# Weight slots of a transformer block's MLP loaded singly and in pairs

## Chip, core and metric

The kernel runs on one core of a Trainium2 chip. The metric is the device time of one execution in microseconds (us). The matrix engine is called PE here (PEld is its weight load), the vector engine DVE, the scalar engine ACT, the general engine POOL; SP is the engine whose queue issues nearly all transfers (DMAs).

## What is computed

A block of attention and MLP on 64 sequences of 128 tokens with 512 features, all in float32. The attention part comes first; the change lies in the MLP, with hidden width 2048:

```python
x = x_in + (out @ proj_w + proj_b)
x_in = x
h = film(rmsnorm(x, norm2_w), cond, film2_w, film2_b)
h = jax.nn.gelu(h @ mlp_w1 + mlp_b1, approximate=False) @ mlp_w2 + mlp_b2
return x_in + h
```

## The kernel before

**Stages.** The attention part works through 16 groups of 512 tokens. While it runs, the MLP's weights are combined and split into a high and a low part each, and stored to DRAM scratch as 56 "slots" for the first matrix (`wu`) and 56 for the second (`wd`). A slot is 128 partitions by 2 KB, 256 KB in all. The MLP then works through 8 pairs (`PAIRS`) of groups, 1024 tokens each. Each pair is a 2x2 block product with seven sub-products P1 to P7 in place of eight: the **up phase** (56 slots of `wu`, function `up`), then the **down phase** (56 slots of `wd`, function `down`). Each slot costs six matmuls of 128x512 on PE. All 112 slots are fetched again from DRAM for each pair, so 896 loads in all.

**The ring.** The slots go through a ring of eight buffers in SBUF (`ring`, `RING = 8`). Slots are counted by a running number w over all pairs; slot w of the stream lies in buffer w mod 8. SP runs through `load_slot(w)` in order. Its wait is on `slot_done`, which PE raises by one at the end of each slot: `sp.wait_ge(slot_done, w - RING + 1)`, that is, until the slot that used the buffer before is done. Each buffer has a semaphore of its own, `slot_loaded[w % RING]`, on which PE waits ahead of the slot's first matmul (`pe.wait_ge(slot_loaded[w % RING], 16 * (w // RING + 1))` in `up`).

**What else stands in SP's queue.** SP issues in the order of the program and waits in that order. In a pair's up phase, between the slot loads, come loads of the next pair's input (`load_hn_part`, ahead of slots 0, 2, 4 and 6), stores of the last pair's output (`store_out`, behind slots 7, 9 and 13), and the norm's round trip: behind slot 23, `norm2_to_row(p + 1)` stores the reciprocal norms of the next 1024 tokens to DRAM (`rs2_scratch`, the profile's rs_scratch, L348). The values lie one to a partition and column, so that 1024 single values of 4 bytes are written:

```python
sp.dma_start(rs2[m].rearrange("(b p) -> p b", p=P), rstd2[:],
             allow_slow_non_contiguous=True).then_inc(rstd2_stored, 16)
```

Behind slot 28, `load_norm2_row(p + 1)` (L353) waits until this store has landed, and reads the values back as a row for all partitions. The last pair has no next one, so there are seven such round trips beside the slots, one in each of pairs 0 to 6. (An eighth, for pair 0's own norm, lies in the attention part.) In the down phase come the loads of the residual (`xres`, behind slots 24, 26, 28 and 30).

Lines that the prediction names: L362 is the load of a slot, L647 the matmuls of `up`, L667 and L675 those of `down`, L348 and L353 the store and the reading back of the norms.

Of the kernel before, what the change touches and what calls it, by code (L numbers as in the profile page):

```python
# [20 lines left out]
F32 = mybir.dt.float32  # L21
F32R = mybir.dt.float32r
# [4 lines left out]
P = 128  # L27
# [9 lines left out]
RING = 8  # L37
# [36 lines left out]
def stream(p, phase, i):  # L74

    return 2 * SLOTS * p + SLOTS * phase + i


def cond_block_kernel(nc, x, xT, cols, condT, wqT, wkT, wvT, wp, f1w, f2w, w1, w2, outT, x2T, wu, wd, rs, rs2):
# [22 lines left out]
    with ExitStack() as ctx:  # L102
        def at(kb, name, shape, dt=F32):
            return nc.alloc_sbuf_tensor_at(name, shape, dt, offset=SBUF_BASE + int(kb * 1024))

        def sem(name):
            return ctx.enter_context(nc.semaphore(name))

        def sems(name, n):
            return [sem(f"{name}{i}") for i in range(n)]  # L110


        ring = [at(2 * r, f"ring{r}", [P, 2, 2, P], F32R) for r in range(RING)]
        x11, x12, x21, x22 = (at(16 + 16 * i, n, [P, HALF, TOK]) for i, n in enumerate(("x11", "x12", "x21", "x22")))
        stage_hi = [at(80 + 8 * r, f"stage_hi{r}", [P, 2, TOK], F32R) for r in range(2)]
        stage_lo = [at(84 + 8 * r, f"stage_lo{r}", [P, 2, TOK], F32R) for r in range(2)]
# [38 lines left out]
        h = [at(152, "h0", [P, KD, TOK]), at(48, "h1", [P, KD, TOK])]  # L155
# [68 lines left out]
        def x2_halves(n):  # L224

            return 32 * (n // 3 + 1)
# [31 lines left out]
        hn_scaled, mod_dve, mod_act, mixed, op_hi_done, op_lo_done = (  # L258
            sem(n) for n in ("hn_scaled", "mod_dve", "mod_act", "mixed", "op_hi_done", "op_lo_done"))

        slot_loaded, slot_done = sems("slot_loaded", RING), sem("slot_done")
        up_p1_copied, up_u2, up_v, up_c22, up_c21, up_c12 = (
            sem("up_" + n) for n in ("p1_copied", "u2", "v", "c22", "c21", "c12"))
        gelu11, gelu12, gelu21, gelu22 = (sem(n) for n in ("gelu11", "gelu12", "gelu21", "gelu22"))
# [18 lines left out]
        def _(sp):  # L283
# [68 lines left out]
                sp.wait_ge(rstd2_stored, 16 * m + 16)  # L352
                sp.dma_start(norm2_row[:], rs2[m:m + 1, :].broadcast_to([P, PAIR])).then_inc(row2_loaded, 16)  # L353

            def load_slot(w):
                i = w % SLOTS
                if w == 0:
                    sp.wait_ge(op_lo_done, 3)
                if w >= RING:
                    sp.wait_ge(slot_done, w - RING + 1)  # L360
                src = wu if (w // SLOTS) % 2 == 0 else wd
                sp.dma_start(ring[w % RING][:].bitcast(F32).rearrange("p t h c -> p (t h c)"),  # L362
                             src[i]).then_inc(slot_loaded[w % RING], 16)


            sp.dma_start(vecs[:], cols).then_inc(loaded["vecs"], 16)
# [22 lines left out]
            for n in range(GROUPS):  # L389
                if n == 0:  # L390
                    sp.wait_ge(prod_full[KD - 1], 2)
                    load_xT(2)
                else:
                    store_x2(n - 1, 1)
                    if n + 2 <= LAST:
                        sp.wait_ge(x2_stored[(n - 1) % 3], x2_halves(n - 1))
                        load_xT(n + 2)
                    if n - 1 < CHUNKS:
                        store_w_chunk(n - 1)
                if n < CHUNKS:  # L400
                    load_w_src(n)
                if n == CHUNKS:
                    load_hn(0)
                if n == 12:
                    norm2_to_row(0)
                    load_norm2_row(0)
                if n + 3 <= LAST:
                    load_x_tok(n + 3)
                if n + 2 <= LAST:
                    norm1_to_row(n + 2)  # L410
                    load_norm1_row(n + 2)
                if n == LAST:
                    for w in range(RING):
                        load_slot(w)
                    load_hn(1)
                store_x2(n, 0)
            store_x2(LAST, 1)
# [7 lines left out]

            for p in range(PAIRS):
                for i in range(SLOTS):
                    if p > 0 or i >= RING:
                        load_slot(stream(p, 0, i))
                    if p > 0:  # L430
                        if i in (1, 3, 5) and p < PAIRS - 1:
                            load_hn_part(p + 1, (i + 1) // 2)
                        if i == 7:
                            store_out(p - 1, 1, 0, down_c21, p)
                        if i == 9:
                            store_out(p - 1, 0, 0, down_c11, p)
                        if i == 13:
                            store_out(p - 1, 0, 1, down_c12, p)
                    if p < PAIRS - 1:
                        if i == 23:  # L440
                            norm2_to_row(p + 1)
                        if i == 28:
                            load_norm2_row(p + 1)
                for i in range(SLOTS):
                    load_slot(stream(p, 1, i))
                    if i == 24:
                        if p < PAIRS - 1:
                            sp.wait_ge(op_lo_done, 7 * (p + 1) + 3)
                        wait_used(sp, stored, 64 * p)
                        for n in (2 * p, 2 * p + 1) if p > 0 else (0, 1, LAST - 1, LAST):  # L450
                            sp.wait_ge(x2_stored[n % 3], x2_halves(n))
                    if i in (24, 26, 28, 30):
                        k = (i - 24) // 2
                        sp.dma_start(xres[:, k, :], x2T_chunks[:, k, PAIR * p:PAIR * p + PAIR]).then_inc(xres_loaded[k], 16)
                    if i == 54:
                        store_out(p, 1, 1, down_c22, p + 1)
                    if i == 55 and p + 2 < PAIRS:
                        hn_free(p + 2)
                        load_hn_part(p + 2, 0)
# [82 lines left out]
        def _(pe):  # L542
# [86 lines left out]
            def up(p, jj, q):  # L629
                s, w = jj % 2, stream(p, 0, 7 * jj + UP_ORDER.index(q))  # L630
                if jj == 0:
                    pe.wait_ge(op_lo_done, 7 * p + SPLIT_ORDER.index(q) + 1)
                if q in FRESH:
                    if jj < 2 and p > 0:
                        pe.wait_ge({"P1": down_c11, "P6": down_u2, "P7": down_c21, "P5": down_c12}[q], p)
                    elif jj >= 2:
                        pe.wait_ge({"P1": gelu11, "P6": up_u2, "P7": up_c21, "P5": up_c12}[q], HALF * p + jj - 1)
                    if q == "P1" and jj == 2 and p < PAIRS - 1:
                        pe.wait_ge(stat_read, p + 2)
                else:  # L640
                    pe.wait_ge({"P2": up_p1_copied, "P4": up_v, "P3": up_c22}[q], HALF * p + jj + 1)
                pe.wait_ge(slot_loaded[w % RING], 16 * (w // RING + 1))
                a, to = ring[w % RING], bank(q, s)
                steps = [t for kt in range(2) for t in split3(a[:, kt, 0, :], a[:, kt, 1, :],
                                                              op_hi[q][:, kt, :], op_lo[q][:, kt, :])]
                for t, (wt, b) in enumerate(steps):
                    mm = pe.matmul(to, wt, b, start=q in FRESH and t == 0, stop=t == len(steps) - 1,  # L647
                                   skip_group_check=True)
                mm.then_inc(slot_done, 1)

            def down(p, q, ss):
                i = DOWN_ORDER.index(q)
                st = 28 * p + 4 * i + ss
                w = stream(p, 1, HALF * i + 2 * ss)
                r = st % 2
                if ss == 0:
                    if q in FRESH:
                        pe.wait_ge({"P1": gelu11, "P5": up_c12, "P6": up_u2, "P7": up_c21}[q], HALF * p + HALF)
                    else:
                        pe.wait_ge({"P2": down_p1_copied, "P4": down_v, "P3": down_c22}[q], p + 1)  # L660
                pe.wait_ge(hi_done, st + 1)
                for e in range(2):
                    pe.wait_ge(slot_loaded[(w + e) % RING], 16 * ((w + e) // RING + 1))
                    a = ring[(w + e) % RING]
                    for dt in range(2):
                        for part in range(2):
                            mm = pe.matmul(bank(q, dt), a[:, dt, part, :], stage_hi[r][:, e, :],  # L667
                                           start=q in FRESH and ss == 0 and e == 0 and part == 0, stop=False,
                                           skip_group_check=True)
                mm.then_inc(hi_used, 1)  # L670
                pe.wait_ge(lo_done, st + 1)
                for e in range(2):
                    a = ring[(w + e) % RING]
                    for dt in range(2):
                        mm = pe.matmul(bank(q, dt), a[:, dt, 0, :], stage_lo[r][:, e, :], start=False,  # L675
                                       stop=ss == 3 and e == 1, skip_group_check=True)
                    mm.then_inc(slot_done, 1)
# [614 lines left out]
```

## Time and profile before

| | |
|---|---|
| median of three runs | 1958.31 us (1956.57 to 1962.69) |
| the profiled execution | 1959.42 us, its span from the first to the last instruction 1957.5 us |
| mean granted clock of PE | 0.958 of full speed |
| MLP | from about 692 us to the end |
| PE busy | 1810.6 us (92%) |
| slot loads | 448 + 448 of 256.0 KB, median 3.2 and 2.8 us from issue to landing |
| store of 1024 norms (4 KB) | 8 times, median 12.1 us to landing |

The profile counts time from the first instruction. "Idle before" an instruction is how long its engine stood still, with what ended the wait. A transfer's time goes from its issue to its landing, the moment its semaphore is complete. PE's granted clock is a share of full speed: 1.00 is 2.4 GHz, 0.50 is 1.2 GHz.

### The profile page before, as it was taken

To read this page: it belongs to the slowest core of one execution; us is meant where nothing else is said; L and a number is where in the kernel's file an instruction comes from. 1 tells how busy PE (TensorE), PEld (TensorE's weight loads), DVE (VectorE), ACT (ScalarE), POOL (GpSimd) and SP (SyncE) were. 2 spreads that over 40 slices of the span, in tenths; PEclk is the share of its full clock that TensorE was granted. 3 is DMA by queue.
4 is the path that set the end of the run, shared out by engine and by line. 5 is a ranking of instruction groups with operands and counts; after the bars stand their busy time and mean duration, and the time that the engine had idled before them with its cause. 6 is when DMAs were issued, how large, how long until landed. Compare 5 with 4: busy or idle time off the path is not lost.

```text
span 1957.5 us, 23417 instructions
## 1 busy us (share of the span) xinstructions
PE 1810.6 (92%) x8606; PEld 1517.7 (78%) x8606; DVE 1162.4 (59%) x1551; ACT 864.3 (44%) x1450; POOL 179.5 (9%) x202
## 2 busy tenths in 40 slices
PE   6998777666899999999999999999999999999999
PEld 5886566555688878887887887887888788788887
DVE  2443222222555646865875884884786697587466
ACT  3433222222535435543553553653554454354344
POOL 0224443331000000000000000000000000000000
PEclk7898888888999999999999999999999999999999
DMA  7444444445433257686787678677677677777766
GB/s 223 135 167 167 167 166 167 167 167 188 140 109 91 77 180 218 236 274 179 233 278 190 203 267 235 189 244 247 207 236 262 206 232 279 192 229 232 205 213 210
DMA packets 219072, 391.87 MB, mean 200 GB/s; under 512 B 36176, under 2 KB 40272, under 8 KB 218960
## 3 DMA queue, kind: packets, MB, share of 16 engines
q1 hardware_dynamic: 218288, 390.11, 62.7%
q8 instruction: 70, 1.15, 0.3%
q14 instruction: 42, 0.34, 0.1%
q10 hardware_dynamic: 672, 0.26, 0.1%
HBM read 327.32 MB, written 62.98 MB: 199 GB/s over the span
## 4 chain that ended last, share of the span: by engine, by line
PE 73%; DMA 17%; POOL 4%; SPq 4%; ACT 1%; issue 1%; DVE 0%; POOLq 0%; DVEq 0%; ACTq 0%
PE psum L647 28%; PE psum L667 21%; PE psum L675 10%; PE psum L545 7%; DMA ring<-wu_scratch 4%; DMA rs_scratch<-rstd 4%; DMA w_src<-w_dram 4%; DMA x2T_scratch<-xT_in 2%; SPq L326 2%; PE psum L617 1%; POOL w_out L519 1%; PE psum L581 1%; PE psum L582 1%; PE psum L586 1%; DMA wp_sb<-wp_dram 1%; PE psum L561 1%
## 5 line engine op out<-in xcount | busy, mean ns | idle before, releaser
L647 PE MATMUL psum<-op_hi_P,ring 128*128 128x512 f32 x1792 | 558.0, 393 | 17.3 <-DMA ring<-wu_scratch 17.2
L667 PE MATMUL psum<-stage_hi,ring 128*128 128x512 f32 x1792 | 442.5, 389 | 0.0
L647 PEld LDWEIGHTS psum<-op_hi_P,ring 128*128 128x128 f32 x1792 | 337.5, 189 | 90.9 <-issue 21.6
L667 PEld LDWEIGHTS psum<-stage_hi,ring 128*128 128x128 f32 x1792 | 336.4, 188 | 69.7
L647 PE MATMUL psum<-op_lo_P,ring 128*128 128x512 f32 x896 | 350.6, 391 | 0.0
L828 ACT CAST stage_hi<-x 128x1024 fp32r<-128x1024 f32 x224 | 235.4, 1054 | 235.2 <-PE psum L667 223.1
L1156 DVE TENSOR_TENSOR stage_lo<-x,stage_hi 128x1024 fp32r<-128x1024 f32 x224 | 273.5, 1224 | 72.3 <-ACT stage_hi L828 72.1
L812 ACT ACTIVATE x<-x,vecs 128x512 f32<-128x512 f32 x192 | 138.1, 723 | 329.8 <-DVE x L1143 329.7
L675 PE MATMUL psum<-stage_lo,ring 128*128 128x512 f32 x896 | 239.5, 389 | 0.0
L647 PEld LDWEIGHTS psum<-op_lo_P,ring 128*128 128x128 f32 x896 | 169.4, 189 | 36.0
L675 PEld LDWEIGHTS psum<-stage_lo,ring 128*128 128x128 f32 x896 | 168.2, 188 | 35.0
L969 DVE SCALAR_TENSOR_TENSOR h<-xT_in,norm_row 128x512 f32<-128x512 f32 x64 | 39.9, 686 | 187.5 <-DMA norm_row<-rs_scratch 187.5
L1143 DVE TENSOR_TENSOR x<-psum,u 128x512 f32<-128x512 f32 x128 | 85.7, 688 | 89.4 <-PE psum L647 89.4
L783 ACT ACTIVATE g<-psum,wk_bq 128x512 f32<-128x512 f32 x64 | 44.1, 689 | 187.3 <-PE psum L586 187.2
L770 ACT ACTIVATE h<-h,film 128x128 f32<-128x128 f32 x128 | 51.0, 481 | 166.3 <-DVE h L969 166.3
L1162 DVE TENSOR_TENSOR x<-x,x 128x1024 f32<-128x1024 f32 x96 | 117.0, 1219 | 0.0
L581 PE MATMUL psum<-h_hi,qk_hi 128*128 128x512 f32 x256 | 111.7, 436 | 0.1
L608 PE MATMUL psum<-ident,probs 128*128 128x128 f32 x64 | 13.7, 353 | 106.0 <-DVE probs L1114 106.0
L582 PE MATMUL psum<-h_hi,qk_lo 128*128 128x512 f32 x256 | 106.7, 417 | 0.0
L545 PE MATMUL psum<-vp_hi,h_hi 128*128 128x512 f32 x256 | 101.2, 395 | 0.0
L545 PE MATMUL psum<-vp_lo,h_hi 128*128 128x512 f32 x256 | 99.7, 390 | 0.0
L545 PE MATMUL psum<-vp_hi,h_lo 128*128 128x512 f32 x256 | 99.7, 389 | 0.0
(140 smaller groups left out, 2174.7 us busy)
## 6 DMA issues: line engine op xcount, KB each, us to landing
ring<-wu_scratch SPq DMA_DIRECT2D x448, 256.0 KB, 3.2
ring<-wd_scratch SPq DMA_DIRECT2D x448, 256.0 KB, 2.8
x_tok<-x_dram SPq DMA_DIRECT2D x16, 1024.0 KB, 11.6
xT_in<-xT_dram SPq DMA_DIRECT2D x16, 1024.0 KB, 6.6
x2T_scratch<-xT_in SPq DMA_DIRECT2D x32, 512.0 KB, 5.1
hn<-x2T_scratch SPq DMA_DIRECT2D x32, 512.0 KB, 6.4
xres<-x2T_scratch SPq DMA_DIRECT2D x32, 512.0 KB, 5.3
out_dram<-xres SPq DMA_DIRECT2D x32, 512.0 KB, 4.9
```

The costliest lines, as they stand in the source:

```text
L545: mm = pe.matmul(bank_ap, a, b, start=t == 0, stop=t == len(steps) - 1)
L581: pe.matmul(gv[j], qk_hi[:, k, tokens(j)], h_hi[p][:, k, :], start=k == 0, stop=False)
L582: pe.matmul(gv[j], qk_lo[:, k, tokens(j)], h_hi[p][:, k, :], start=False, stop=False)
L647: mm = pe.matmul(to, wt, b, start=q in FRESH and t == 0, stop=t == len(steps) - 1, skip_group_check=True)
L667: mm = pe.matmul(bank(q, dt), a[:, dt, part, :], stage_hi[r][:, e, :], start=q in FRESH and ss == 0 and e == 0 and part == 0, stop=False, ...
L675: mm = pe.matmul(bank(q, dt), a[:, dt, 0, :], stage_lo[r][:, e, :], start=False, stop=ss == 3 and e == 1, skip_group_check=True)
L770: last = nc.scalar.activation(at_b, at_b, ACT.Identity, bias=film1[:, KD + k, c:c + 1], scale=film1[:, k, c:c + 1])
L812: nc.scalar.activation(into[:, jj, :], source, ACT.Gelu, bias=col("b1")[:, tile:tile + 1]).then_inc(sem_done, 1)
L828: nc.scalar.copy(stage_hi[st % 2][:], down_source[q][:, 2 * ss:2 * ss + 2, :]).then_inc(hi_done, 1)
L1143: dve.tensor_tensor(into, bank(q, s), other[:, s, :], ALU.add).then_inc(sem_done, 1)
L1156: dve.tensor_tensor(stage_lo[st % 2][:], down_source[DOWN_ORDER[i]][:, 2 * ss:2 * ss + 2, :], stage_hi[st % 2][:].bitcast(F32), ALU.subtra ...
L1162: dve.tensor_tensor(into[:, at_s, :], a[:, at_s, :], b[:, at_s, :], ALU.subtract).then_inc(sem_done, 1)
```

## The change

Two neighbouring slots are loaded by one transfer of 512 KB into a double buffer; there are four double buffers where there were eight single ones, on the same bytes of SBUF. `load_slots(w)` is called for even w alone. Its wait is for the later of the two slots that used the buffers before, `w - RING + 2` in place of `w - RING + 1`. There is one semaphore for each double buffer. The order of the slots, their bytes and PE's matmuls are the same.

```diff
-        ring = [at(2 * r, f"ring{r}", [P, 2, 2, P], F32R) for r in range(RING)]
+        ring_pair = [at(4 * r, f"ring{r}", [P, 2, 2, 2, P], F32R) for r in range(RING // 2)]
+        ring = [ring_pair[r // 2][:, r % 2] for r in range(RING)]
...
-            def load_slot(w):
+            def load_slots(w):
                 i = w % SLOTS
                 if w == 0:
                     sp.wait_ge(op_lo_done, 3)
                 if w >= RING:
-                    sp.wait_ge(slot_done, w - RING + 1)
+                    sp.wait_ge(slot_done, w - RING + 2)
                 src = wu if (w // SLOTS) % 2 == 0 else wd
-                sp.dma_start(ring[w % RING][:].bitcast(F32).rearrange("p t h c -> p (t h c)"),
-                             src[i]).then_inc(slot_loaded[w % RING], 16)
+                r = w % RING // 2
+                sp.dma_start(ring_pair[r][:].bitcast(F32).rearrange("p s t h c -> p s (t h c)"),
+                             src[i:i + 2].rearrange("s p n -> p s n")).then_inc(slots_loaded[r], 16)
...
-                    if p > 0 or i >= RING:
-                        load_slot(stream(p, 0, i))
+                    if i % 2 == 0 and (p > 0 or i >= RING):
+                        load_slots(stream(p, 0, i))
...
-                pe.wait_ge(slot_loaded[w % RING], 16 * (w // RING + 1))
+                pe.wait_ge(slots_loaded[w % RING // 2], 16 * (w // RING + 1))
...
+                pe.wait_ge(slots_loaded[w % RING // 2], 16 * (w // RING + 1))
                 for e in range(2):
-                    pe.wait_ge(slot_loaded[(w + e) % RING], 16 * ((w + e) // RING + 1))
```

SP's queue around the norms' store in the up phase of pair 1, before (slots 22 to 29 and the round trip; `ring6` is the buffer, 128x512 the elements):

```order
L362 DMA ring6_55<-wu_scratch 128x512 [waits slot_done]
L362 DMA ring7_56<-wu_scratch 128x512 [waits slot_done]
L348 DMA rs2_scratch<-rstd2_109 128x8x1 [waits rstd2_done]
L362 DMA ring0_49<-wu_scratch 128x512 [waits slot_done]
L362 DMA ring1_50<-wu_scratch 128x512 [waits slot_done]
L362 DMA ring2_51<-wu_scratch 128x512 [waits slot_done]
L362 DMA ring3_52<-wu_scratch 128x512 [waits slot_done]
L362 DMA ring4_53<-wu_scratch 128x512 [waits slot_done]
L353 DMA norm2_row_88<-rs2_scratch 128x1024 [waits rstd2_stored]
L362 DMA ring5_54<-wu_scratch 128x512 [waits slot_done]
```

And now (the pair 22 and 23, the store, the pairs 24 to 29, the reading back, the pair 30 and 31):

```order
L365 DMA ring3_52<-wu_scratch 128x2x512 [waits slot_done]
L349 DMA rs2_scratch<-rstd2_105 128x8x1 [waits rstd2_done]
L365 DMA ring0_49<-wu_scratch 128x2x512 [waits slot_done]
L365 DMA ring1_50<-wu_scratch 128x2x512 [waits slot_done]
L365 DMA ring2_51<-wu_scratch 128x2x512 [waits slot_done]
L354 DMA norm2_row_84<-rs2_scratch 128x1024 [waits rstd2_stored]
L365 DMA ring3_52<-wu_scratch 128x2x512 [waits slot_done]
```

The store stands behind slot 23 as before, and slot 24 is the first behind it as before; slot 24 now comes in one transfer with slot 25, and slot 29 has moved ahead of the reading back.

PE in the up phase at slots 24 to 26, before (an up phase takes its sub-products in the order P1, P6, P7, P5, P2, P4, P3; slot 24 is a P5, slot 25 a P2):

```order
L647 MATMUL psum<-op_hi_P5_71,ring0_49 128x512 [waits slot_loaded0,up_c12]
L647 MATMUL psum<-op_hi_P5_71,ring0_49 128x512
L647 MATMUL psum<-op_lo_P5_78,ring0_49 128x512
L647 MATMUL psum<-op_hi_P5_71,ring0_49 128x512 x2
L647 MATMUL psum<-op_lo_P5_78,ring0_49 128x512
L647 MATMUL psum<-op_hi_P2_72,ring1_50 128x512 [waits slot_loaded1,up_p1_copied]
...
L647 MATMUL psum<-op_hi_P4_68,ring2_51 128x512 [waits slot_loaded2,up_v]
```

And now:

```order
L651 MATMUL psum<-op_hi_P5_67,ring0_49 128x512 [waits slots_loaded0,up_c12]
L651 MATMUL psum<-op_hi_P5_67,ring0_49 128x512
L651 MATMUL psum<-op_lo_P5_74,ring0_49 128x512
L651 MATMUL psum<-op_hi_P5_67,ring0_49 128x512 x2
L651 MATMUL psum<-op_lo_P5_74,ring0_49 128x512
L651 MATMUL psum<-op_hi_P2_68,ring0_49 128x512 [waits slots_loaded0,up_p1_copied]
...
L651 MATMUL psum<-op_hi_P4_64,ring1_50 128x512 [waits slots_loaded1,up_v]
```

No matmul has moved. Slot 24 waited for its own transfer; now it waits for the semaphore of the transfer that brings slot 25 too.

## Rows read from the trace of the kernel before

**Rows 1.** The page: busy us, share of the span and instructions by engine.

```profile
PE 1810.6 (92%) x8606; PEld 1517.7 (78%) x8606; DVE 1162.4 (59%) x1551; ACT 864.3 (44%) x1450; POOL 179.5 (9%) x202
```

**Rows 2.** Waits, PE's and SP's: us in total, times, longest us.

```profile
PE psum L647 <- DMA ring<-wu_scratch: 17.2, 9, 3.8
...
SPq L353 <- DMA rs_scratch<-rstd: 47.8, 8, 12.0
```

**Rows 3.** Timeline of SP's queue, pair 1: start us, length us, what.

```profile
870.97 7.61 SPq L362 DMA_DIRECT2D ring<-wu_scratch  x5
878.62 0.43 SPq L348 DMA_DIRECT2D rs_scratch<-rstd  x1
879.61 5.76 SPq L362 DMA_DIRECT2D ring<-wu_scratch  x5
889.97 0.32 SPq L353 DMA_DIRECT2D norm_row<-rs_scratch  x1
890.34 13.79 SPq L362 DMA_DIRECT2D ring<-wu_scratch  x9
```

**Rows 4.** Line L348 in the MLP, its seven stores.

```profile
L348 SPq DMA_DIRECT2D rs_scratch<-rstd x7: 433/433/434, 720.0 to 1667.8; - x7
...
DMA to landing us min/median/max: 10.6/11.9/13.0
```

**Rows 5.** Timeline of PE: restarts after waits for slots, [idle before].

```profile
732.74 0.70 PE L647 MATMUL psum<-op_hi_P,ring 128*128 128x512 f32 x2 [2.22 <-DMA ring<-wu_scratch]
...
892.93 0.77 PE L647 MATMUL psum<-op_hi_P,ring 128*128 128x512 f32 x1 [3.83 <-DMA ring<-wu_scratch]
...
1052.31 0.70 PE L647 MATMUL psum<-op_hi_P,ring 128*128 128x512 f32 x2 [2.53 <-DMA ring<-wu_scratch]
...
1365.88 0.76 PE L647 MATMUL psum<-op_hi_P,ring 128*128 128x512 f32 x1 [2.84 <-DMA ring<-wu_scratch]
...
1522.78 0.47 PE L647 MATMUL psum<-op_hi_P,ring 128*128 128x512 f32 x1 [0.93 <-DMA ring<-wu_scratch]
...
1525.22 0.70 PE L647 MATMUL psum<-op_hi_P,ring 128*128 128x512 f32 x2 [0.81 <-DMA ring<-wu_scratch]
...
1680.49 0.70 PE L647 MATMUL psum<-op_hi_P,ring 128*128 128x512 f32 x2 [2.20 <-DMA ring<-wu_scratch]
```

**Rows 6.** The load of slot 25 in pairs 0, 1, 6: issue, time to landing.

```profile
L362 SPq DMA_DIRECT2D ring<-wu_scratch x1: 319/319/319, 722.4 to 722.4; - x1
...
DMA to landing us min/median/max: 12.0/12.0/12.0
...
L362 SPq DMA_DIRECT2D ring<-wu_scratch x1: 319/319/319, 881.0 to 881.0; - x1
...
DMA to landing us min/median/max: 12.5/12.5/12.5
...
L362 SPq DMA_DIRECT2D ring<-wu_scratch x1: 320/320/320, 1670.2 to 1670.2; - x1
...
DMA to landing us min/median/max: 11.9/11.9/11.9
```

**Rows 7.** Stretches behind four waits: us, engines' busy (instructions), granted clock, DMA.

```profile
734.30:737.60 3.30, 3.11 (x8) 2.48 (x8) 1.29 (x2) 0.81 (x2) 0.00 (x0) 0.50 1.04 385
891.30:898.00 6.70, 5.07 (x12) 4.04 (x13) 1.29 (x2) 0.72 (x1) 0.00 (x0) 0.50 0.94 359
1052.20:1055.60 3.40, 3.29 (x14) 2.54 (x15) 1.29 (x2) 0.82 (x2) 0.00 (x0) 1.00 0.97 364
1365.70:1369.10 3.40, 3.22 (x8) 2.57 (x9) 0.28 (x1) 0.00 (x0) 0.00 (x0) 0.50 1.04 343
```

**Rows 8.** Chain of waits in pair 3's up phase; slot loads at 900:940, then 846:868.

```profile
1172.42 16.32 PE psum L647 x72
...
ring<-wu_scratch SPq DMA_DIRECT2D x22, 256.0 KB, 2.8
...
ring<-wu_scratch SPq DMA_DIRECT2D x17, 256.0 KB, 6.7
```

## What was predicted before the run

> **What bounds the kernel now.** The page first: PE is busy 92% of the span [rows 1], so only what makes PE stand still, or slows it, moves the end. In the MLP an up phase runs at a steady beat: 72 matmuls, that is 12 slots, in 16.32 us [rows 8], 1.36 us a slot. No load can shorten that. The view of waits then says where PE stood still for a slot: nine times, 17.2 us in all, always for `wu`, never for `wd` [rows 2]. This is the only wait that the change can touch.
>
> The timelines tell why. In pair 1 SP issues the norms' store at 878.62, and slot 24 behind it at 879.61 [rows 3]. SP's next instruction that waits for the store starts at 889.97 [rows 3], so the store took 11.3 us; the seven stores took 10.6 to 13.0, median 11.9 [rows 4]. Slot 25, issued at 881.0, took 12.5 us, so it landed at 893.5 [rows 6]; loads in a quiet stretch take 2.8 [rows 8]. PE restarted on slot 24 at 892.93 after standing still for 3.83 us [rows 5]. So what is issued behind the store lands behind the store, and the ring of eight slots holds out for 9.5 us (seven slots of 1.36) against some 12 to 13. It happens once in each of pairs 0 to 6; rows 5 show pairs 0, 1, 2, 4, 5 (twice there, for slots 24 and 25) and 6. SP's own wait (47.8 us, [rows 2]) is not the cause: slots 24 to 28 were issued ahead of it.
>
> A second loss follows the wait: the granted clock. It was 0.50 (1.2 GHz) behind the waits of 2.22 us in pair 0, 3.83 in pair 1 and 2.84 in pair 4, and 1.00 (2.4 GHz) behind the 2.53 of pair 2 [rows 5, 7]. In 3.4 us at the low level 8 matmuls ran, at the high level 14 [rows 7], so 3.4 us at half speed cost 1.7 us. Pair 1 had twice as long at the low level (6.7 us) and the others 3.3 to 3.4 [rows 7], so four times 1.7, 6.8 us, are lost before.
>
> **The change part by part.**
>
> *Issues and semaphores.* 448 issues on SP go away, and one wait per stage on PE. SP's issues lie beside PE's work, and PE waits for no slot outside the nine places: 0 us. If that cover were gone, an issue of 0.32 us [rows 6] would stand in front of each slot of 1.36, which still fits.
>
> *The later issue of even slots.* An even slot is now issued when slot w-7 is done, not w-8, so 6 slots or 8.2 us ahead of its use, where there were 9.5. No row shows a ring load of 512 KB. Its time lies between the 2.8 of a quiet load and the 6.7 of loads among the input and output transfers at a pair's start [rows 8]; both are under 8.2. I take 0 us here, with one place kept open (third rival). In the down phase two slots take 2.72 us together, the lead is the same 8.2, and PE never waits there now.
>
> *The store's place.* The pair (22, 23) waits for the same count as slot 23 alone did (23-7 = 22-6 = 16), so the store goes out at the same moment, and slot 24 is behind it as before. But 512 KB stand directly ahead of the store where there were 256 KB. When the queue drains, two slots land about 0.7 us apart (pair 1: PE restarts on slot 24 at 892.93, about 0.1 after its landing, and slot 25 lands at 893.5 [rows 5, 6]). So the store may land 0 to 0.7 us later: over seven, 0 to 4.9. I take the middle, **2.5 us**, since a part of slot 22 was still under way before too.
>
> *The semaphore that slots 24 and 25 share.* This is the main term. PE may start slot 24 only when slot 25 has landed as well. Slot 25's landing less PE's restart on slot 24: pair 0 722.4 + 12.0 - 732.74 = 1.7; pair 1 0.6; pair 6 1670.2 + 11.9 - 1680.49 = 1.6 [rows 5, 6]; in pair 5 PE's second restart at 1525.22 puts it at 2.3 or 2.4 [rows 5]; pairs 2, 3 and 4, read in the same way, 1.4, 1.1, 0.9. Sum of seven 9.6; with the 0.1 from landing to restart in each, 10.4. What PE had waited for slot 25 on its own in pairs 0 and 5 (0.2 and 0.81 [rows 5]) is in it already and goes off: **9.4 us**. The slots behind do not add a second wait: in pair 1's chain the loads drain at 0.7 us a slot against PE's 1.36. The bounds: 0, if both halves land when slot 24 does now, and 10.4.
>
> The Trainium skill speaks against me here: "DMA: Bandwidth & Descriptors", section "Bandwidth", has a fixed part of about 2 us in every transfer and asks for large ones. By its fit, as an estimate, the two halves would be 0.6 us apart at each of the seven places, some 4 us in place of 9.4, and the forecast 5 us lower; the 0.6 of pair 1 agrees, the 1.7, 2.3 and 1.6 of pairs 0, 5 and 6 do not, and there the row decides.
>
> *The clock behind longer waits.* The seven waits were 2.2, 3.8, 2.5, 1.7, 2.8, 0.9 and 2.2 (pair 3's 1.7 is what is left of the nine's 17.2). With the two terms above they become about 4.3, 4.8, 4.4, 3.2, 4.2, 3.7 and 4.2. All are above 2.84; of the two that long before, both cost the clock, and the longest cost it twice over [rows 5, 7]. I take one stretch of 1.7 us in each pair and a second one in two: nine in place of four, **8.5 us**. The bounds are no more than now (0), and two in every pair (14 in place of 4, 17).
>
> *The reading back.* Slots 28 and 29 go ahead of SP's wait together, since slot 21 ends (about 886.4) before the store lands. The row read back is issued at the landing as before; slots 30 and 31 follow it with some 8 us until they are used. 0 us.
>
> **Sum.** 9.4 + 2.5 + 8.5 = 20.4 us. The profiled execution's own time is 1959.4, so 1979.8; the median of the runs lies 1.1 us below it, which gives 1978.7, and I say **1978 us**.
>
> **The rivals.**
>
> *First: the larger transfer is the cheaper one, no change.* Both halves land when slot 24 does now and the store isn't held up. Then PE restarts at the same moments, the two waits for slot 25 (1.0 us) go, the clock falls as often as now: 1957 us. For it: pair 1's two slots were only 0.6 us apart, and the data is the same. Against it: the 1.7, 2.3 and 1.6 of the other pairs, in which half the bytes of the pair were still missing when slot 24 had come.
>
> *Second: the store lands sooner, faster.* Slots 24 and 25 now come into the queue 1.4 us later for slot 24, and fewer transfers stand around the store. From a landing of about 8.5 us on (11.9 now, and the fastest of the seven still 10.6 [rows 4]) seven waits of 4 us on average shrink to about half a us, and the clock holds: 17.2 - 4 and 6.8 gained, 20 us: 1938. It decides in its favour from about 10.2 us, where waits and stretches stand as they do now. Against it: all seven took 10.6 or more, and the same bytes stand behind the store.
>
> *Third: the pair's start waits as well, slower still.* At the start of an up phase, where input and output transfers lie between the slots, a load takes 6.7 us [rows 8]; the lead is 8.2. If 512 KB take 2 us more there, the six starts of pairs 1 to 6 wait about 0.5 to 1.5 us each: another 3 to 9 us, 1981 to 1987. For it: the lead is left with 1.5 us. Against it: the queue carries the same bytes in the same order there, so that the pair should land when its odd slot lands now.
>
> **How the numbers follow.** The forecast has 0.70, the third rival 0.11, the first 0.14, the second 0.05. The median of this kernel tells about 0.3%, 5.9 us, from no change. The forecast's own range runs from 9.4 alone (1968) to 10.4 + 4.9 + 17 (1990). The first rival and the second hold 0.19 together; the range of 8 in 10 reaches down to where the shared semaphore costs half of what I take and the clock nothing more, 1963, and up to 1989. Faster by over 0.3%: 0.05; within it: 0.14; slower by over 0.3%: 0.81.
>
> **What would show it.** In the profile after: PE's wait for `wu` slots in seven places in place of nine, of 3 to 5 us each and 26 to 31 us in sum (17.2 before); the store's landing 0 to 0.7 us longer than 11.9 in the median; granted clock 0.50 behind most of the seven restarts; 1.36 us a slot everywhere else, and no wait for `wd`. I am wrong if the seven waits don't grow (first rival), if the store takes under 10.5 us (second), or if PE waits for a slot at a pair's first slots (third); and the clock's term is wrong if stretches behind waits of over 3 us stay at 1.00.

## The result and the profile after

The changed kernel took **1977.57 us** in the median (1975.99 to 1981.96), beside 1957.44 for the kernel before: a ratio of 1.0103, with a 95% interval of 1.0076 to 1.013. Run again beside the experiments it was 1987.39 against 1962.84, ratio 1.0125 (1.0109 to 1.0141). It is slower by about 1%, 20 us at first and 25 us the second time; 20 were forecast.

The page of the changed kernel and its view of waits, as in [rows 1, 2]. Matmuls keep the same number, and PE's waits for `wu` slots have grown from 17.2 to 31.3 us:

```profile
PE 1818.0 (92%) x8606; PEld 1523.6 (77%) x8606; DVE 1162.5 (59%) x1551; ACT 864.4 (44%) x1450; POOL 179.6 (9%) x202
...
PE psum L651 <- DMA ring<-wu_scratch: 31.3, 8, 5.1
```

SP's queue in pair 1, the answer to [rows 3]: the pair 22 and 23 (the second of the two loads in the first row) goes out 0.4 us ahead of the store, and the pair 24 and 25 leaves 2.3 us behind the store, where slot 24 left 1.0 us behind it:

```profile
874.88 3.08 SPq L365 DMA_DIRECT2D ring<-wu_scratch  x2
878.00 0.47 SPq L349 DMA_DIRECT2D rs_scratch<-rstd  x1
880.32 5.80 SPq L365 DMA_DIRECT2D ring<-wu_scratch  x3
891.81 0.33 SPq L354 DMA_DIRECT2D norm_row<-rs_scratch  x1
892.19 11.68 SPq L365 DMA_DIRECT2D ring<-wu_scratch  x4
```

PE's restarts, with the idle time before them (timeline of PE), to be read beside [rows 5]. In each of the first six pairs PE waits 4.0 to 5.1 us at slot 24; in pair 6 it waits 2.40 us at slot 22 and 0.82 us at slot 24:

```profile
732.42 0.70 PE L651 MATMUL psum<-op_hi_P,ring 128*128 128x512 f32 x2 [4.39 <-DMA ring<-wu_scratch]
...
893.45 0.74 PE L651 MATMUL psum<-op_hi_P,ring 128*128 128x512 f32 x1 [5.00 <-DMA ring<-wu_scratch]
...
1054.55 0.76 PE L651 MATMUL psum<-op_hi_P,ring 128*128 128x512 f32 x1 [5.07 <-DMA ring<-wu_scratch]
...
1215.90 0.76 PE L651 MATMUL psum<-op_hi_P,ring 128*128 128x512 f32 x1 [4.03 <-DMA ring<-wu_scratch]
...
1377.75 0.77 PE L651 MATMUL psum<-op_hi_P,ring 128*128 128x512 f32 x1 [4.97 <-DMA ring<-wu_scratch]
...
1538.63 0.77 PE L651 MATMUL psum<-op_hi_P,ring 128*128 128x512 f32 x1 [4.62 <-DMA ring<-wu_scratch]
...
1694.34 0.69 PE L651 MATMUL psum<-op_hi_P,ring 128*128 128x512 f32 x2 [2.40 <-DMA ring<-wu_scratch]
...
1699.53 0.70 PE L651 MATMUL psum<-op_hi_P,ring 128*128 128x512 f32 x2 [0.82 <-DMA ring<-wu_scratch]
```

The stretches in which PE ran at the granted clock of 0.50 (columns as in [rows 7], with the sum in the last row). There is one behind every store; before, behind three of seven:

```profile
733.10:736.40 3.30, 3.30 (x10) 2.53 (x9) 1.29 (x2) 0.72 (x1) 0.00 (x0) 0.50 0.99 384
893.50:896.90 3.40, 3.40 (x8) 2.71 (x9) 0.53 (x1) 0.00 (x0) 0.00 (x0) 0.50 1.03 398
1054.60:1060.70 6.10, 6.10 (x15) 4.75 (x16) 1.29 (x2) 1.38 (x2) 0.00 (x0) 0.50 0.67 263
1215.90:1221.10 5.20, 5.20 (x12) 4.10 (x13) 1.29 (x2) 0.72 (x1) 0.00 (x0) 0.50 0.79 312
1377.80:1381.50 3.70, 3.70 (x9) 2.96 (x10) 0.81 (x2) 0.08 (x1) 0.00 (x0) 0.50 1.04 404
1538.70:1542.00 3.30, 3.30 (x8) 2.62 (x9) 0.43 (x1) 0.00 (x0) 0.00 (x0) 0.50 1.04 411
1695.70:1699.00 3.30, 3.01 (x8) 1.80 (x6) 0.94 (x2) 0.00 (x0) 0.00 (x0) 0.50 0.68 177
sum 28.30, PE 28.01 PEld 21.47 DVE 6.59 ACT 2.90 POOL 0.00; mean PE 4.00 PEld 3.07 DVE 0.94 ACT 0.41 POOL 0.00
```

The two profiled spans differ by 1976.2 - 1957.5 = 18.7 us. Waits account for 31.3 - 17.2 = 14.1. The clock: 28.3 us at half speed cost 14.2; the kernel before had 11.3 us of it while PE ran (pairs 0, 1 and 4, counted from the restarts), 5.6; so 8.5 more. Together 22.6. Against it, PE's first matmul on a slot started at 689.7 where it was 692.2 before, 2.5 us that belong to the attention part of these two executions and not to the change (run again on one chip, the two kernels started there at 696.4 and 696.0). That makes 20.1; the 1.4 us between it and 18.7 were not traced.

Outside these places nothing changed: loads in the quiet stretch 900 to 940 took 3.6 us for 512 KB (2.8 for 256 KB, [rows 8]), and no other slot was waited for, neither at the starts of the pairs nor in the down phase.

### The profile page after: what moved, and what is told of

The parts are those of the page before. It is cut to its first block, busy times and chain, and to the rows that moved or that the text cites. A ratio compares the mean times of both kernels' runs of the same rounds, so it can differ in the third digit from the quotient of the medians.

```text
span 1976.2 us, 22969 instructions
## 1 busy us (share of the span) xinstructions
PE 1818.0 (92%) x8606; PEld 1523.6 (77%) x8606; DVE 1162.5 (59%) x1551; ACT 864.4 (44%) x1450; POOL 179.6 (9%) x202
## 4 chain that ended last, share of the span: by engine, by line
PE 73%; DMA 17%; POOL 4%; SPq 4%; ACT 1%; issue 1%; DVE 0%; POOLq 0%; DVEq 0%; ACTq 0%
PE psum L651 29%; PE psum L671 21%; PE psum L679 10%; PE psum L549 7%; DMA ring<-wu_scratch 4%; DMA rs_scratch<-rstd 4%; DMA w_src<-w_dram 4%; DMA x2T_scratch<-xT_in 2%; SPq L327 2%; PE psum L621 1%; POOL w_out L523 1%; PE psum L585 1%; PE psum L586 1%; PE psum L590 1%; DMA wp_sb<-wp_dram 1%; PE psum L565 1%
## 5 line engine op out<-in xcount | busy, mean ns | idle before, releaser
L651 PE MATMUL psum<-op_hi_P,ring 128*128 128x512 f32 x1792 | 563.8, 396 | 31.3 <-DMA ring<-wu_scratch 31.3
## 6 DMA issues: line engine op xcount, KB each, us to landing
x_tok<-x_dram SPq DMA_DIRECT2D x16, 1024.0 KB, 11.5
```

## The experiments

They ran in three rounds, each on a chip of its own and beside the kernel before, which took 1963 to 1964 us there. What is compared is the ratio to it; "over" and "under" in us are differences of the medians.

**The kernel before, once more.** Its own ratio is a measure of the noise.

> The kernel before once more, for its profile on the same chip and as a measure of noise: ratio 1.000 within 0.3%; waits for slots 14 to 20 us, two to four stretches of low clock.

1961.9 us, ratio 0.9994 (0.9982 to 1.0005); waits of 17.2 us again, two stretches of low clock, one each in pairs 4 and 6 where the first profile had them in 0, 1 and 4. So the sum of the waits is steady, and where the clock falls behind waits of about 2 to 3 us is not.

**One wait for two slots, nothing else.** The kernel before, single loads at their old moments:

```diff
                 pe.wait_ge(slot_loaded[w % RING], 16 * (w // RING + 1))
+                if w % 2 == 0:
+                    pe.wait_ge(slot_loaded[w % RING + 1], 16 * (w // RING + 1))
```

> The kernel before, with its 896 single loads; the one edit is that in the up phase PE waits, ahead of an even slot, for the odd slot behind it too. Theory (slot 24 must wait for slot 25, which lands 0.6 to 2.5 us later behind the norms' store): PE's waits grow from 17 to 25 to 28 us, the clock falls behind more of them, and the time is 9 to 18 us over the kernel before. Rival (the ring's cushion is eaten by the later issue and the longer transfer, not by the shared wait): no change, within 2 us. Second rival (512 KB in front of the store hold it up): no change either.

1978.51 us, ratio 1.0076 (1.0059 to 1.0093), 15 us. Its waits for slots:

```profile
PE psum L649 <- DMA ring<-wu_scratch: 27.8, 8, 4.9
```

The shared wait alone makes the waits grow by 10.6 us (4.9 of the 27.8 are at slot 22 in pairs 0 and 3, where PE now waits there for a late slot 23; the rest is at slot 24) and the clock fall behind all seven. That is the main term of the prediction, and its size.

**The later issue, nothing else.** The kernel before, single loads and a semaphore each, but even slots issued together with the odd one:

```diff
-                    sp.wait_ge(slot_done, w - RING + 1)
+                    sp.wait_ge(slot_done, w - RING + 2 - w % 2)
```

> The kernel before with single loads, of which the even ones are issued one slot later, at the moment of the odd one, as the changed kernel does. Theory: slot 24 is behind the store either way and lands with it; within 3 us of the kernel before. Rival (the shorter lead costs): 5 us or more over it, with waits at other slots than 24 and 25.

1980.93 us, ratio 1.0089 (1.0074 to 1.0104), 17 us. The expectation was wrong, but not in the rival's way: six of the seven waits are at slot 24, and one at slot 23 in pair 0, whose load was issued 0.5 us ahead of the store, took 12.2 us and landed shortly before it ("caught" below). The view of waits, then SP's queue and the load of slot 24 in pair 1:

```profile
PE psum L647 <- DMA ring<-wu_scratch: 27.6, 7, 5.1
```

```profile
883.43 0.43 SPq L348 DMA_DIRECT2D rs_scratch<-rstd  x1
885.31 5.76 SPq L362 DMA_DIRECT2D ring<-wu_scratch  x5
894.62 0.32 SPq L353 DMA_DIRECT2D norm_row<-rs_scratch  x1
```

```profile
L362 SPq DMA_DIRECT2D ring<-wu_scratch x1: 319/319/319, 885.3 to 885.3; - x1
...
DMA to landing us min/median/max: 12.5/12.5/12.5
```

Slot 24 left 1.9 us behind the store, where it left 1.0 behind it before, and landed at 885.3 + 12.5 = 897.8, 3.2 us behind the store's landing at 894.6. Over the seven pairs it landed 2.2 us behind the store on average, before 0.8. So the place behind the store is not the same for all that is behind it: 0.9 us later into the queue came out 1.4 us later, and seven times that is about the 10.4 us by which the waits grew.

**Slots 24 and 25 by a transfer each, at the pair's moment.** The changed kernel otherwise:

```diff
+                if w % (2 * SLOTS) == 24:
+                    sp.dma_start(ring[0][:].bitcast(F32).rearrange("p t h c -> p (t h c)"),
+                                 src[i]).then_inc(slots_loaded[0], 16)
+                    sp.dma_start(ring[1][:].bitcast(F32).rearrange("p t h c -> p (t h c)"),
+                                 src[i + 1]).then_inc(slot25_loaded, 16)
+                    return
```

> The changed kernel, with slots 24 and 25 of each up phase (and no others) loaded by one transfer each, each with a semaphore of its own, both issued at the moment at which the pair was. Theory (shared semaphore): nearly all of the loss goes, the time is 0 to 6 us over the kernel before; slot 24 lands about 0.7 us or more ahead of 25. Rival (pairs as such, with their later issue, eat the cushion): stays 15 to 20 us over the kernel before. Second rival (512 KB in front of the store hold it up): about 5 us less than the changed kernel, 12 to 15 over the kernel before.

1975.91 us, ratio 1.0069 (1.0052 to 1.0086), 12 us over the kernel before. The theory as it stood falls: sharing the semaphore was taken away, and by the ratios more than half of the loss stayed. Waits were 26.3 us. Slot 24 did land 0.6 to 0.8 us ahead of slot 25, but on average 2.0 us behind the store, where it had landed 0.8 behind it in the kernel before. The number lies in the window of the second rival (512 KB in front of the store), so that had to be told from the later issue of slot 24, which is still in this kernel.

**The same, with slot 24 at its old moment.** One slot ahead of slot 25; 512 KB still stand in front of the store, and all other slots come in pairs:

```diff
-                    sp.wait_ge(slot_done, w - RING + 2)
+                    sp.wait_ge(slot_done, w - RING + 2 - (w % (2 * SLOTS) == 24))
...
+                    sp.wait_ge(slot_done, w - RING + 2)
                     sp.dma_start(ring[1][:].bitcast(F32).rearrange("p t h c -> p (t h c)"),
                                  src[i + 1]).then_inc(slot25_loaded, 16)
```

> The changed kernel, in which slots 24 and 25 of each up phase come by a transfer each with a semaphore each, and slot 24 is issued at its old moment, one slot ahead of slot 25; all other slots stay in pairs. Splitting alone (the run before) brought little, and issuing later alone cost as much as the whole change. Theory now (slot 24 must be behind the store by itself and early; the later issue and the shared semaphore each push it to where slot 25 lands): within 4 us of the kernel before. Rival (pairs elsewhere, above all 22 and 23 ahead of the store, make the loss): 10 us or more over the kernel before.

1968.85 us, ratio 1.0033 (1.0021 to 1.0046), 6 us over the kernel before and 18.5 under the changed kernel beside it. That is nearer to the theory than to the rival, and outside both windows. Some two thirds to three quarters of the loss went with the way slots 24 and 25 of seven pairs are loaded; some 6 us are left. Waits, and slot 24 in pair 1:

```profile
PE psum L662 <- DMA ring<-wu_scratch: 24.3, 12, 4.3
```

```profile
L367 SPq DMA_DIRECT2D ring<-wu_scratch x1: 332/332/332, 884.4 to 884.4; - x1
...
DMA to landing us min/median/max: 13.3/13.3/13.3
```

Issued 1.0 us behind the store (883.41), it landed at 897.7, 0.2 to 0.3 behind the store's 897.44, as in three of the seven pairs of the kernel before. Over the seven pairs it landed 0.4 us behind the store on average. What is left of the waits is not at slot 24 alone, as the restarts show (pair 0 at slot 22, then pair 3 at slots 24 and 25):

```profile
735.08 0.47 PE L662 MATMUL psum<-op_hi_P,ring 128*128 128x512 f32 x1 [4.26 <-DMA ring<-wu_scratch]
...
1214.48 0.70 PE L662 MATMUL psum<-op_hi_P,ring 128*128 128x512 f32 x2 [1.72 <-DMA ring<-wu_scratch]
...
1217.61 0.70 PE L662 MATMUL psum<-op_hi_P,ring 128*128 128x512 f32 x2 [1.51 <-DMA ring<-wu_scratch]
```

Of the 24.3 us, 13.4 are at slot 24 (16.2 and 13.4 in the two profiles of before), 6.6 at slot 25 (1.0 and 2.9) and 4.3 at slot 22, whose transfer with slot 23 was caught by the store in pair 0 (none there in the first profile of before, 0.9 at slot 23 in the second). The store itself took 12.6 us on average, 11.9 and 11.5 before. How the 6 us divide between these, the run doesn't tell. Whether the 512 KB in front make it longer is not settled: the six profiles with two slots' transfer in front have means of 11.9 to 12.7, the four with single loads 11.5 to 12.0, of which one (the later issue alone, 11.8) has 512 KB directly in front as well. It is one execution of each, and no run was made that changes this alone.

**The changed kernel, beside these.**

> The changed kernel once more, beside the experiments on one chip: 1.0 to 1.3% over the kernel before; PE's waits for slots 28 to 33 us in sum, the clock low behind most of them.

Ratio 1.0125, waits of 38.4 us, behind all seven of which the clock was low. The waits of this execution are above what was expected; it was the slowest of its four runs, and its store took 12.6 us on average.

**Matmuls in place of the wait.** The changed kernel, with 18 matmuls ahead of the wait for slot 24, into the bank that slot 24 overwrites:

```diff
+                if w % (2 * SLOTS) == 24 and p < PAIRS - 1:
+                    for _ in range(18):
+                        pe.matmul(bank(q, s), ones_r[:], op_hi[q][:, 0, :], start=True, stop=True, skip_group_check=True)
                 pe.wait_ge(slots_loaded[w % RING // 2], 16 * (w // RING + 1))
```

> The changed kernel, with 18 matmuls more in each of pairs 0 to 6, which write into the bank that slot 24 overwrites, right ahead of the wait for slot 24 (4.1 us at 0.227 us each; the results are the same). The changed kernel waits 4 to 5 us there. Theory (the clock falls because PE stands still, and that costs some 14 us of low clock): the clock stays at 1.00, waits shrink to under 1 us each, the time is 8 to 14 us under that of the changed kernel. Rival (the clock's fall costs little, or comes from something else than standing still): the time stays within 3 us of the changed kernel, or grows by the 29 us of the matmuls if the wait weren't there.

1983.14 us, ratio 1.0109 (1.0089 to 1.0129). The clock stayed at 1.00 all through the MLP, but the ratio was no less than the 1.0103 of the changed kernel's first result. The two had not run side by side, so both ran again together on one chip:

> The changed kernel with the 18 matmuls ahead of slot 24 again, now beside the changed kernel on one chip: the clock stays at 1.00 in the MLP as in the first run; if its fall costs 14 us, the time lies 5 to 12 us under the changed kernel's (some 4 to 6 us go to matmuls that run on after the slot has landed); if the clock costs little, equal to it or above.

1983.11 us, 4.3 under the 1987.39 of the changed kernel (ratios 1.0102 and 1.0125, whose intervals overlap). The stretches behind the stores of pairs 1 and 2, first of the kernel with the matmuls, then of the changed kernel beside it:

```profile
895.00:905.00 10.00, 9.14 (x40) 7.25 (x40) 2.67 (x4) 2.49 (x4) 0.00 (x0) 1.00 0.83 290
1055.00:1065.00 10.00, 8.69 (x39) 6.83 (x38) 2.67 (x4) 2.62 (x5) 0.00 (x0) 1.00 0.88 305
```

```profile
895.00:905.00 10.00, 4.27 (x15) 3.14 (x14) 1.38 (x2) 0.52 (x1) 0.00 (x0) 0.74 0.66 177
1055.00:1065.00 10.00, 4.93 (x20) 3.63 (x19) 2.03 (x3) 1.25 (x3) 0.00 (x0) 0.93 0.52 118
```

That the clock falls because PE stands still is shown: with PE kept busy it stayed at 1.00 in all seven pairs of the first profile and in all but two of the second, and in those two slots 22 and 23 had been late and PE had waited 3.4 and 2.2 us ahead of the matmuls. What it costs is shown less well: by the times 4 us, expected were 5 to 12. In the profiled executions, from the MLP's first matmul, it is 10.6 us, but the changed kernel's was the slowest of its runs.

**The store in rows.** If the store is the cause, it is the place to mend. A partition's eight values go to DRAM as one piece of 32 bytes, 128 pieces in place of 1024 of 4 bytes; DVE reads the row back with a stride of eight:

```diff
-                sp.dma_start(rs2[m].rearrange("(b p) -> p b", p=P), rstd2[:],
-                             allow_slow_non_contiguous=True).then_inc(rstd2_stored, 16)
+                sp.dma_start(rs2[m].rearrange("(p b) -> p b", p=P), rstd2[:]).then_inc(rstd2_stored, 16)
...
-                                             by_batch(norm2_row[:]), ALU.mult, ALU.mult).then_inc(hn_scaled, 1)
+                                             norm2_row[:].rearrange("p (t b) -> p b t", b=2 * GB), ALU.mult, ALU.mult).then_inc(hn_scaled, 1)
```

On the kernel before, and on the changed one:

> The kernel before, in which the norms' store of the MLP writes 128 pieces of 32 bytes in place of 1024 of 4 bytes (a token's place in the scratch row is partition times 8 plus block), and the vector engine reads the row back with a stride of 8. Theory (the 1024 small writes hold the queue for 11 to 13 us, and everything behind them): the store lands in 2 to 5 us, PE's waits for slots go to 0, the clock doesn't fall: 22 to 26 us under the kernel before. Rival (a store to DRAM takes its 10 us whatever the size of its pieces): no change.

> The changed kernel with the same store of 128 pieces. Theory (pairs cost only behind the slow store): the same time as the kernel before with that store, within 3 us, and no wait for slots. Rival (pairs eat the ring's cushion by themselves): 8 us or more over it. Second rival (pairs are cheaper by themselves): 3 us or more under it.

1939.81 us (ratio 0.9878, 0.9859 to 0.9896) and 1938.78 us (0.9869, 0.9851 to 0.9888): 24 us under the kernel before, and the same with pairs as without. PE waits for no slot in either. SP's queue in pair 1, with single loads:

```profile
877.28 0.43 SPq L348 DMA_DIRECT2D rs_scratch<-rstd  x1
878.28 5.76 SPq L361 DMA_DIRECT2D ring<-wu_scratch  x5
884.08 0.43 SPq L352 DMA_DIRECT2D norm_row<-rs_scratch  x1
```

The transfers in the MLP (issues, KB each, median us to landing), with single loads and with pairs:

```profile
ring<-wd_scratch SPq DMA_DIRECT2D x448, 256.0 KB, 2.9
ring<-wu_scratch SPq DMA_DIRECT2D x440, 256.0 KB, 3.0
...
rs_scratch<-rstd SPq DMA_DIRECT2D x7, 4.0 KB, 2.7
```

```profile
ring<-wd_scratch SPq DMA_DIRECT2D x224, 512.0 KB, 3.6
ring<-wu_scratch SPq DMA_DIRECT2D x220, 512.0 KB, 3.7
...
rs_scratch<-rstd SPq DMA_DIRECT2D x7, 4.0 KB, 3.6
```

With single loads the store takes 2.7 us in place of 11.9, and slot 24 in pair 1 2.9 in place of 13.2. Halving the number of transfers is worth nothing here, and costs nothing: the ring's cushion is large enough for either. DVE pays: its product with the row read at a stride takes 2.14 us in place of 1.22, beside PE's work.

**Both norms.** The same for the attention part's store (512 pieces of 4 bytes to 128 of 16), on the kernel before:

> The kernel before with both norms' stores, that of the attention part too, in pieces of a partition's row (128 of 16 bytes in place of 512 of 4 bytes). A version that may beat both kernels: the MLP's 22 to 26 us as above, and in the attention part SP's wait for these stores (148 us in all) shrinks to about a third; how much of it lies on the path is open: 0 to 60 us more.

**1868.38 us**, ratio 0.9515 (0.9494 to 0.9537), the fastest version that was run, 95 us under the kernel before. The page and the stores of the attention part and of the MLP (issues, KB each, median us to landing):

```profile
PE 1801.9 (97%) x8606; PEld 1512.1 (81%) x8606; DVE 1227.9 (66%) x1551; ACT 863.6 (46%) x1450; POOL 184.9 (10%) x202
```

```profile
rs_scratch<-rstd SPq DMA_DIRECT2D x15, 2.0 KB, 1.4
rs_scratch<-rstd SPq DMA_DIRECT2D x8, 4.0 KB, 2.7
```

The fifteen stores of 2 KB took 10.6 us in the run above. Another 71 us come from the attention part, more than was expected: there SP waited for these stores 148 us in all, with other work queued behind, and now waits 39 us.

## Why the prediction was right, and where it wasn't

**The place and the cause: right.** The loss is at the seven stores. Without the slow store the two kernels take the same time, and with slots 24 and 25 loaded as before most of the loss is gone.

**The sum: right, 20.4 forecast and 20.1 measured by the medians; that they lie so close is luck.** Waits grew by 14.1 us, where the shared semaphore and the store's place were put at 11.9. The clock's cost grew by 8.5, as forecast, but from 5.6 to 14.2 and not from 6.8 to 15.3: the prediction counted pair 1's 6.7 us at the low level in full, although PE stood still in 1.6 of them (5.07 busy in [rows 7]). The profiled terms come to 22.6, the 2.5 us of the attention part hid as much, and measured again the loss was 24.6.

**"The later issue of even slots: 0 us" is the step that failed.** I looked at the lead in free stretches, where it does cost nothing, and took slot 24 for caught behind the store either way. The run with the later issue alone cost 17 us. The shared semaphore alone cost 15, both together, with the rest of the change, 20 to 25. The two do not add up: either of them moves the moment at which slot 24 can start to about the moment at which slot 25 lands. Behind the store's landing, slot 24 landed 0.8 and 0.9 us on average in the two profiles of before and 2.2 when issued later, and slot 25 landed 2.3 and 2.9 in the two of before. My 9.4 us were read from slot 25's landing, and so took in both without my knowing. This is why the sum held, and why undoing the semaphore alone (12 us left) brought so little. In order, from the kernel before: pairs elsewhere and 512 KB ahead of the store 0.33%, slot 24 issued later another 0.36%, the shared semaphore another 0.56% (0.34% by the first result's ratio, whose interval overlaps that of the run without it). These ratios come from different chips, so the steps are known to 0.2% or so.

**The store's place, 2.5 us: open.** In the first pair of profiles the store took 11.9 us on average before and after, and in the median 11.3 where 11.9 to 12.6 were forecast. In the second it took 11.5 before and 12.6 after. So there may be something in it, but no run shows this term by itself. The pair 24 and 25 landed 3.0 to 3.2 us behind the store on average in the four profiles that have it, a little more than the 2.3 to 2.9 of slot 25 alone in the three with single loads at their old moments.

**Slots 22 and 23 ahead of the store: missed.** I took no price for them. In pair 6 their transfer, issued 0.4 us ahead of the store, took 10.4 us, and PE waited 2.40 us for it:

```profile
L365 SPq DMA_DIRECT2D ring<-wu_scratch x1: 360/360/360, 1683.8 to 1683.8; - x1
...
DMA to landing us min/median/max: 10.4/10.4/10.4
```

It is not of the pairs alone: slot 23, a single load, took 10.2 us in pair 0 of the kernel before's second profile, and PE waited for it there as well. In pair 0 of four more profiles (the one wait, the split, slot 24 at its old moment, the changed kernel's second) PE waited 3.7 to 5.5 us at slot 22 for this load, and for slot 24 no more.

**The rivals.** That larger transfers pay: no; 3.6 us for 512 KB against 2.8 or 2.9 for 256 KB, and the same time with the store mended. The Trainium skill, "DMA: Bandwidth & Descriptors", section "Anatomy of one DMA — SWDGE (gpsimd) path", gives the fit that the prediction drew on, and gives it for transfers issued from GpSimd; section "Bandwidth", which the prediction names, has the advice to batch. By the fit 256 KB more take 0.6 us, an estimate; the rows, of transfers issued from SP, show 0.7 to 0.8. But PE doesn't wait for the length of a transfer here, only for what the store holds up. That the store lands sooner: no, on average it took as long or longer. That the pairs' starts wait: no, not one.

**What holds the loads behind the store** is told by the rows in part: whatever was issued behind it landed behind it, in all seven pairs of each kernel with the slow store. The same page, section "Queues, rings and completion order", says that a transfer's semaphore lands only after every earlier write of the same DMA engine; the rows agree with that (slot 24 landed 0.2 to 0.3 us behind the store in about half of the pairs in which it was issued 1.0 us behind it, and never ahead). Why 0.9 us later in the queue comes out 1.4 us later, the runs don't show.

## What to carry to other kernels

Before the size of a transfer is changed, look for the slowest transfer in its queue and ask which loads stand behind it: the cushion of a ring counts there, and not in the quiet stretches. A shared semaphore makes the first half as late as the second, and one issue for both sends the first half as late as the second; neither shows where there is slack, and each costs the whole where there is none. Where a small store of single values is that slowest transfer, write it in rows and let the reader take the stride.

## What the runs showed that was not expected

A store of 4 KB in 1024 pieces took 10 to 14 us, and the loads of 256 KB issued 1 to 2 us behind it took as long; in 128 pieces it took 2.7 us among single loads and 3.6 among pairs. A load issued 0.4 to 0.5 us ahead of such a store may be caught as well: it took 10 to 13.5 us in pair 0 of six of the ten profiles with that store and in three later pairs, elsewhere 2.8 to 9.2. And whether PE's clock falls behind a wait of 2 to 3 us can't be told from the wait: behind 2.84 us it fell in two executions, behind 2.22 in one and in another not, behind 2.47 and 2.53 not, and once not behind 3.29.
